# Rows spread to edges by TensorE from SBUF in place of GpSimd gathers, in the sum by source of a graph network

## The diff under test

x1 is written to SBUF as well as stored (`x1s`). For each of 496 slots (an edge tile against a block of 1024 nodes) ACT copies the block in another order (`xblk`), DVE makes a one-hot of the edges' rows (`turned_oneh`), PE multiplies the two, and DVE masks and reduces eight candidates to one row and adds it to `y_sum`, which holds the rows of all edges in SBUF. This runs 13 slot groups ahead of the groups. Equal sources are merged inside a tile of 128 edges only: the mask `tri` is 128 wide, and PE does 7 matmuls a group where it did 28. The scatter-adds go to two tables in turn, and each waits for the last but one, which went to the same table. Both tables are zeroed during the softmax, and node stage 1 loads both; PE adds them while it transposes. Some semaphores are merged, and the relative rows are stored to DRAM (`rel_t`) in the setup, to be loaded broadcast.

```diff
+TABLES = 2
+AHEAD = 13
+EXPAND_TO = SLOT_GROUPS - AHEAD - 1
...
-        sums_all = dram("sums_all", [CLEARS * CLEAR_ROWS, F])
+        sums = [dram(f"sums{k}", [CLEARS * CLEAR_ROWS, F]) for k in range(TABLES)]
+        rel_t = dram("rel_t", [SN, P], BF16)
...
-        node_loads = [[(xin, x), (ain, ft_t)], [(xin, x1_t), (ain, sums_all)], [(xin, x2_t), (ain, None)],
+        node_loads = [[(xin, x), (ain, ft_t)], [(xin, x1_t), (ain, sums[0]), (rin, sums[1])], [(xin, x2_t), (ain, None)],
...
# POOL
-                    for j in range(GJ):
-                        pool.indirect_dma_start(yg[b][:, j, :], None, table,
-                                                bass.IndirectOffsetOnAxis(ap=gidx[b][:, j:j + 1], axis=0)
-                                                ).then_inc(y_gathered[b], 16)
...
-                    if later(i, c, 1):
-
-                        pool.wait_ge(added, 16 * GJ * (2 * i + c))
-                    pool.nop(nofuse=True)
...
+            pool.memset(y_sum, 0.0).then_inc(y_zero, 1)
+            pool.memset(x1s[:, BLOCKS * P:(BLOCKS + 1) * P], 0.0).then_inc(y_zero, 1)
+            def sum_by_source():
+                pool.wait_ge(sums_zero, 16 * CLEARS * TABLES)
+                for n in range(GROUPS):
+                    pool.wait_ge(comb_sb, n + 1)
+                    pool.wait_ge(sidx_done, n + 1)
                     for j in range(GJ):
+                        t = n * GJ + j
+                        if t >= TABLES:
+                            pool.wait_ge(added[t % TABLES], 16 * (t // TABLES))
+                        pool.indirect_dma_start(sums[t % TABLES],
+                                                bass.IndirectOffsetOnAxis(ap=sidx[n % 2][:, j:j + 1], axis=0),
+                                                cmb[n % 2][:, j, :], None, compute_op=ALU.add
+                                                ).then_inc(added[t % TABLES], 16)
...
# ACT
+                def copy_blocks(i, c):
...
+                    if later(i, c, 2):
+                        act.wait_ge(expand_ps, 2 * i + c - 1)
+                    for j in range(SG):
+                        last = act.activation(xblk[b][:, j * P:(j + 1) * P].rearrange("p (f q) -> p q f", f=F),
+                                              x1s[:, bass.ds(at[j], P)].rearrange("p (q f) -> p q f", f=F), ACT.Copy)
+                    last.then_inc(blk_done, 1)
+
                 def step(i, c):
                     b = c % 2
                     n = 2 * i + c
+                    copy_blocks(i, c + AHEAD + 2)
                     act.wait_ge(comb_ps, n + 1)
                     if later(i, c, 2):
-                        act.wait_ge(added, 16 * GJ * (n - 1))
+                        for k in range(TABLES):
+                            act.wait_ge(added[k], 16 * landed(k, i, c - 1))
                     act.activation(cmb[b][:, :, :].rearrange("p a b -> p (a b)"),
                                    ps[3][:, 512 * b:512 * b + GJ * F], ACT.Copy).then_inc(comb_sb, 1)
...
# PE
+                    for j in range(SG):
+                        last = pe.matmul(ps[b][:, j * P:(j + 1) * P], turned_oneh[b][:, j * P:(j + 1) * P],
+                                         xblk[b][:, j * P:(j + 1) * P], start=True, stop=True)
+                    last.then_inc(expand_ps, 1)
+
+                for n in range(AHEAD + 1):
+                    expand(n)
+                for n in range(GROUPS):
+                    b = n % 2
+                    expand(n + AHEAD + 1)
                     pe.wait_ge(eq_done, n + 1)
-                    if later(i, c, 2):
+                    pe.wait_ge(y_done_all, min(GJ * (n + 1) + BLOCKS, SLOT_GROUPS * SG))
+                    if n >= 2:
                         pe.wait_ge(comb_sb, n - 1)
                     for t in range(GJ):
-                        for j in range(t, GJ):
-                            last = pe.matmul(ps[3][:, 512 * b + t * F:512 * b + (t + 1) * F],
-                                             eqm[b][:, EQ0[j] + t * P:EQ0[j] + (t + 1) * P], yg[b][:, j, :],
-                                             start=j == t, stop=j == GJ - 1)
+                        at = (n * GJ + t) * F
+                        last = pe.matmul(ps[3][:, 512 * b + t * F:512 * b + (t + 1) * F],
+                                         eqm[b][:, t * P:(t + 1) * P], y_sum[:, at:at + F], start=True, stop=True)
                     last.then_inc(comb_ps, 1)
...
-                pe.transpose(ps[0][:, 512 * par_:512 * par_ + P], ain[c % 2][:, g * P:(g + 1) * P],
-                             ident).then_inc(b_tps, 1)
+                pe.matmul(ps[0][:, 512 * par_:512 * par_ + P], ain[c % 2][:, g * P:(g + 1) * P], ident,
+                          start=True, stop=False)
+                pe.matmul(ps[0][:, 512 * par_:512 * par_ + P], rin[c % 2][:, g * P:(g + 1) * P], ident,
+                          start=False, stop=True).then_inc(b_tps, 1)
...
# DVE
+                    dve.tensor_scalar(turned_oneh[b], rel_row[b], sl_s[:, 0:1], None,
+                                      ALU.is_equal).then_inc(turned_done, 1)
+
+                def expand(i, c):
+                    if not inside(i, c, SLOT_GROUPS):
+                        return
+                    turned_one_hot(i, c + 1)
                     b = c % 2
                     n = 2 * i + c
-                    dve.wait_ge(sum_in[b], 48 * (nth(i, c) + 1))
+                    dve.wait_ge(expand_ps, n + 1)
+                    if later(i, c, 1):
+                        dve.wait_ge(red_done, n)
+                    dve.tensor_tensor(
+                        masked.rearrange("p (s f j) -> p s f j", s=SG, f=F),
+                        ps[b][:, :].rearrange("p (s f j) -> p s f j", s=SG, f=F),
+                        jmask[:, bass.ds(n * SG * PACK, SG * PACK)].rearrange("p (s j) -> p s j", s=SG)
+                        .unsqueeze(2).broadcast_to((P, SG, F, PACK)), ALU.mult).then_inc(masked_done, 1)
+                    dve.wait_ge(masked_done, n + 1)
+                    if later(i, c, 1):
+                        dve.wait_ge(y_done_all, SG * n)
+                    dve.tensor_reduce(red.rearrange("p (s f) -> p s f", s=SG),
+                                      masked.rearrange("p (s f j) -> p s f j", s=SG, f=F), AX, ALU.add
+                                      ).then_inc(red_done, 1)
...
+                    dve.wait_ge(red_done, n + 1)
+                    for j in range(SG):
+                        if j or later(i, c, 1):
+                            dve.wait_ge(y_done_all, SG * n + j)
+                        o = y_sum[:, bass.ds(at[j], F)]
+                        dve.tensor_tensor(o, o, red[:, j * F:(j + 1) * F], ALU.add).then_inc(y_done_all, 1)
...
                     if later(i, c, 2):
-                        dve.wait_ge(added, 16 * GJ * (n - 1))
+                        for k in range(TABLES):
+                            dve.wait_ge(added[k], 16 * landed(k, i, c - 1))
                     dve.tensor_tensor(sidx[b][:, :], kmd[:, :], kcf[b][:, :], ALU.add).then_inc(sidx_done, 1)
...
+                def step(i, c):
+                    expand(i, c + AHEAD)
+                    keys(i, c + 1)
+
+                turned_one_hot(0, 0)
+                dve.wait_ge(y_zero, 2)
+                dve.wait_ge(mask_done, 1)
+                for n in range(AHEAD):
+                    expand(0, n)
+                keys(0, 0)
+                expand_steps(dve, step)
```

More of the change, by code:

```diff
@@ L134, in build_program @@
         acc = arena[:, 0:(BLOCKS + 1) * P]
+        x1s = acc
         prm16 = arena[0:F, 0:F + F * P]
@@ L221, in build_program @@
         tile_of = lambda k: spare[k][:, 0:W]
+        krow = [t[:, 0:G].bitcast(I32) for t in ain]
+        eqm = [t[:, 0:G] for t in yout]
+        y_sum = extra[:, 0:COLS * F]
+        red = extra[:, COLS * F:COLS * F + SG * F]
+        turned_oneh, xblk = ([spare[2 * k + b] for b in range(2)] for k in range(2))
+        masked = spare[4]
+        rel_row = [spare[5 + b][:, 0:UNIT // 2].bitcast(BF16) for b in range(2)]
         dy = extra[:, 0:COLS * F].rearrange("p (t f) -> p t f", f=F)
@@ L265, in build_program @@
         ft_scattered = pair("ft_scattered")
[L267 to L271, removed]
+        sum_in, rel_in, added = pair("sum_in"), pair("rel_in"), pair("added")
+        y_zero, blk_done, turned_done, expand_ps, masked_done, red_done, y_done_all = (
+            sem(n) for n in ("y_zero", "blk_done", "turned_done", "expand_ps", "masked_done", "red_done", "y_done_all"))
+        first_in, row_made, counted, v_shift, v_ones, v_n, v_t, v_b, v_idx = (
+            sem(n) for n in ("first_in", "row_made", "counted", "v_shift", "v_ones", "v_n", "v_t", "v_b", "v_idx"))
+        v_rows, v_rel, v_cast, v_turned, v_off, slots_done, offs_in, src_in, type_in = (
+            sem(n) for n in ("v_rows", "v_rel", "v_cast", "v_turned", "v_off", "slots_done", "offs_in",
                              "src_in", "type_in"))
@@ L277, in build_program @@
```

(149 more changed lines are left out.)

81 lines of the change are left out of this document (29 added, 52 removed).

## What the kernel has to compute

```python
row, col = (edge_index[0], edge_index[1])   # src, dst
xr = x[row]
xc = x[col]
messages = jnp.einsum('eu,ev,uvw->ew', xr, xc, W_tp)
out = jnp.zeros((x.shape[0], D), dtype=x.dtype).at[row].add(messages)
return out @ weight.T + bias
...
x = _layernorm(x + _L0_gnn_ref(...), axis=-1)      # x1
x = _layernorm(x + _L1_gnn_ref(x, ...), axis=-1)   # x2
```

## The kernel as it stood

| what | value |
|---|---|
| time, three runs | 5783.68 us median (5776.15 to 5785.52) |
| the profiled execution's own time | 5792.06 us |
| span of the profiled execution | 5790.2 us |
| busy over the span | PE 62%, DVE 63%, ACT 26%, POOL 60% |
| last store of x1 issued at | 1573.43 us |
| 1680 to 2700 us (sum by source) | POOL 828.83 us busy, PE 545.06, DVE 237.41, ACT 11.84 |
| 2820 to 3300 us (mostly bilinear) | DVE 418.37 us busy, PE 331.39, POOL 280.36 |
| granted TensorE clock | 1.00 from 1680 to 2700 us, 0.92 from 2820 to 3300, 0.61 from 3640 to 3900 |

### Profiler output for the unedited kernel

The page is one execution under the profiler, slowest core; times in us unless marked ns, Lnnn a source line. Parts: engine busy times, 40 slices in busy tenths (PEclk is TensorE's granted clock), DMA queues, the critical chain, the costliest instruction groups (busy, mean ns, idle before and its releaser), DMA issues. The chain is left out here.

```text
span 5790.2 us, 55576 instructions
## 1 busy us (share of the span) xinstructions
PE 3566.4 (62%) x13227; PEld 2693.0 (47%) x13227; DVE 3668.4 (63%) x5658; ACT 1514.9 (26%) x3562; POOL 3499.0 (60%) x3049
## 2 busy tenths in 40 slices
PE   5888888888065555555477743445344453867586
PEld 2444444444065455555456533444244432767532
DVE  6999999999622222222299984564456675555688
ACT  3555555555200000000033320112011142222133
POOL 3777777776178888888755567771677404777100
PEclk9999999999999999999999875567656655565698
DMA  3111111111522222222211100004100131000022
GB/s 86 31 31 32 32 31 33 31 31 26 141 28 24 28 24 27 25 24 28 23 29 38 38 17 7 7 7 125 15 7 7 36 114 35 7 7 7 23 87 70
DMA packets 399247, 204.97 MB, mean 35 GB/s; under 512 B 139018, under 2 KB 372046, under 8 KB 399138
## 3 DMA queue, kind: packets, MB, share of 16 engines
q1 hardware_dynamic: 267314, 181.00, 11.0%
q0 software_dynamic: 131840, 22.92, 6.9%
HBM read 132.58 MB, written 51.85 MB: 32 GB/s over the span
## 5 line engine op out<-in xcount | busy, mean ns | idle before, releaser
L1013 PE MATMUL ps<-arena 128*128 128x128 f32 x2976 | 677.3, 420 | 734.7 <-DVE arena L1396 661.5
L973 PE MATMUL ps<-yg,extra 128*128 128x16 f32 x3136 | 678.2, 374 | 706.6 <-DMA yg<-x_t,gidx 706.2
L629 POOL DMA_INDIRECT extra<-x_t,srci x784 | 795.3, 1014 | 524.0 <-issue 524.0
L973 PEld LDWEIGHTS ps<-yg,extra 128*128 128x128 f32 x3136 | 673.1, 333 | 711.6 <-issue 546.7
L1013 PEld LDWEIGHTS ps<-arena 128*128 128x128 f32 x2976 | 628.9, 322 | 775.7 <-issue 775.7
L935 PE MATMUL ps<-edge_in,wl 17*128 17x512 f32 x784 | 704.4, 1076 | 43.1 <-DMA edge_in<-far_row 41.0
L610 POOL DMA_INDIRECT sums_all<-cmb,sidx x392 | 614.7, 1568 | 123.6 <-issue 118.8
L1413 DVE TENSOR_TENSOR arena<-arena,ps 128x128 f32 x1488 | 427.9, 288 | 360.6 <-PE ps L1013 183.9
L574 POOL DMA_INDIRECT xg<-in_x,xidx x392 | 457.2, 1166 | 310.8 <-DVE xp L1230 201.2
L1350 DVE TENSOR_TENSOR sidx<-kmd,kcf 128x7 int32<-128x7 f32 x56 | 9.7, 174 | 924.4 <-DMA sums_all<-cmb,sidx 924.4
L563 POOL DMA_INDIRECT ft_t<-fts,fidx x392 | 506.1, 1291 | 139.2 <-issue 117.6
(11 more groups left out here) (185 smaller groups left out, 6069.3 us busy)
## 6 DMA issues: line engine op xcount, KB each, us to landing
edge_in<-far_row SPq DMA_DIRECT2D x98, 256.0 KB
arena<-in_src_row SPq DMA_DIRECT2D x56, 448.0 KB, 3.6
x_t<-yout SPq DMA_DIRECT2D x42, 448.0 KB, 3.4
xin<-x_t SPq DMA_DIRECT2D x42, 448.0 KB, 4.7
ain<-arena SPq DMA_DIRECT2D x42, 448.0 KB, 5.0
extra<-x_t,srci POOLq DMA_INDIRECT x784, 2.4
edge_in<-x_t SPq DMA_DIRECT2D x28, 448.0 KB, 4.7
sums_all<-zero SPq DMA_DIRECT2D x44, 144.0 KB
```

Source lines behind the costliest of these rows:

```text
L629: pool.indirect_dma_start(dy[:, t, :], None, table, bass.IndirectOffsetOnAxis(ap=srci[:, t:t + 1], axis=0)).then_inc(d_gathered[n % QUEUE] ...
L973: last = pe.matmul(ps[3][:, 512 * b + t * F:512 * b + (t + 1) * F], eqm[b][:, EQ0[j] + t * P:EQ0[j] + (t + 1) * P], yg[b][:, j, :], start= ...
L1013: last = pe.matmul(ps[2][:, j * P:(j + 1) * P], oneh[b][:, j * P:(j + 1) * P], placed[b][:, j * P:(j + 1) * P], start=True, stop=True)
```

## On the chip

The kernel now needs 5.9% less time.

The kernel after took 5443.76 us in the median of eight runs (5437.53 to 5448.69), the kernel before 5783.36 us beside it (5776.15 to 5785.96): a ratio of 0.9413, 95% interval 0.9403 to 0.9423.

A forecast was written before the change was run, and what follows sets the result against it. POOL's queue was taken to bound the sum by source; 1573 + 110 + 805 would end it near 2488, about 380 us earlier than 2867, with some microseconds for the second table. Forecast 5410 us, range 5330 to 5530.

The forecast's parts named there:

- The main cause: Sum by source: POOL's queue sets the time; taking the gathers off it leaves 392 x 1.86 = 729 us of scatter-adds.
- The wait for the last but one: Scatter-adds on POOL: two issues take 3.7 us, a landing about 3.0 to 3.1, so the median wait is already over.
- The allowance: Scatter-adds on POOL: 2.0 to 2.1 us each for slower landings, 785 to 825 us in all.
- The other ground: Sum by source: the new path's broadcast loads share the DMA engines with the scatter-adds; no separate size given.
- The strongest way to the other side: Scatter-adds: the wait for the table exposes slow landings every time, making 5895 us; slower was given 0.04.
- The 5895 us forecast for two tables: Slow case of the scatter-adds: 6.6 us landings over two tables, 3.3 each; 392 x 3.3 + 110 = 1404 us against 1294.
- The price on DVE and the late start: DVE: about 7 us a slot group, 11 with keys per group; first scatter-add about 110 us after 1573.4, where it was 42.7.
- The term that was mis-sized: Second table: its zeroing, loads and matmuls were to cost some microseconds.
- the forecast 2488: End of the sum-by-source stage: 1573 + 110 + 805 = 2488, about 380 us earlier than 2867.

## Review

### Why the prediction was right

**The main cause.** POOL's queue set the time of the sum by source, and the gathers were what could leave it. The gain was forecast from that, and two runs show it from either side: the kernel before with only its gathers left out took 5381.5 us against 5799.8, and the kernel after with POOL's gathers put back in place of the spreading took 5771.0, 0.995 of the kernel before. From the first to the last scatter-add the time fell from 1247.5 to 829.6 us, 418 us; the rest of the kernel gave back about 70.

The Trainium skill, "Perfetto Trace Analysis", section "DMA Instruction — SWDGE (GPSIMD)", says that for a DMA whose descriptors GpSimd writes the profiler's end is the end of writing them and not that of moving the data. The traces agree: a scatter-add's row lasts 1.55 us, and it lands 3.1 us after its start in the median. That is why two prices had to be kept apart here, one for the queue and one for the wait.

**The wait for the last but one.** The prediction held that two issues of 1.86 us outlast a landing of 3.1 us, and allowed up to 2.1 us a scatter-add for landings that the new loads slow down, 785 to 825 us in all. Measured were 829.6, just above. The mechanism was right. The allowance came near partly by luck: one of its two grounds, landings of up to 6.6 us in the kernel before, is a misread row. The 6.6 us were a load of the sums by node stage 1; of the scatter-adds before, one in 392 took over 4 us, and the slowest 4.3. The other ground held: after the change 41 took over 5 us and the slowest 6.4, beside the broadcast loads of the keys and rows. They are not spread: all but one of the 61 over 4 us were the second or third scatter-add of a group, and POOL waited 107.9 us in 58 waits, about one a group. With the load of the rows cut from 256 KB to 512 bytes, such a landing took 4.18 us in the median and not 5.26, the waits fell to 62.3 us and the scatter-adds to 778.3.

The loads come at that moment because the same stream of work releases them. DVE writes a group's indices when earlier scatter-adds have landed (one such group at 2105.85 us), and SP waits for the indices before it issues its loads (from 2106.29 us on), so they go out while POOL issues the next scatter-adds (at 2106.45 us).

The Trainium skill, "DMA: Bandwidth & Descriptors", section "Issuing engines are not separate DMA queues", says that DMAs of all issuing engines run on the same 16 DMA engines and interleave. The narrow loads agree: a load that SP issues moved the landing of a transfer that POOL issues by about 1.1 us in the median.

**The strongest way to the other side** was that every landing would be waited for. It is a real price of the change, kept away by the second table: with all scatter-adds sent to one table, each waiting for the one before, the kernel took 6032.5 us, 233 more than before the change. The 5895 us forecast for two tables took the 6.6 us as the landing of every scatter-add. That figure was not a scatter-add's, and after the change a landing of over 5 us came about once in ten; POOL waited for one scatter-add in seven.

**The price on DVE and the late start.** Forecast were 7 us of DVE for a slot group and 110 us from the last store of x1 to the first scatter-add; measured were 6.25 and 98.6. The one-hot took 0.75 us, not 1.2, and the eight small adds 2.33, the low end. DVE stayed below POOL, busy 355 of 834 us.

**The term that was mis-sized** is the second table's "some microseconds". The stretch up to the last store of x1 grew by 24.5 us, and the zeroing of the second table in the softmax loop is about 20 of them: with that zeroing moved behind node stage 0 the last store was issued at 1572.0 us, where two runs beside it that keep it in the loop had 1590.9 and 1592.1. PE's matmuls there waited 65.7 us for the loop's loads after the change and 41.0 before. The rest stands ahead of the loop (the first of these matmuls started 3.1 us later) and in node stage 0, for which the prediction had no term. How much of it is noise stays open: the same loop with one zeroing took 1356.8 us from the first to the last matmul in the kernel before and 1347.0 in the kernel before without its gathers.

The stage ended at 2529.5 us, not at the forecast 2488: 24.5 us of it are this stretch, 24.6 the scatter-adds (829.6 against 805), 3.4 the last scatter-add and the step to the loads, and the shorter start took 11.4 back. Behind the stage the profiled execution was 10.7 us shorter than before, which is not shown to be the change's doing: three kernels with the same code there took 2929.3 to 2935.3 us from the first load of the sums on and not 2912.4 as in the kernel after, beside a kernel before that took 16 to 18 us longer than in the first comparison. One thing does go with the kernel: the 1176 gathers of the three destination passes took 944 ns in the median in the five kernels whose POOL does not gather in the sum by source, and 952 in the two where it does, 9.4 us in sum. Nothing in the change touches them, and why they were shorter stays open.

So the forecast of 5410 us was 34 us low, within its range. The path was right; the scatter-adds and the stretch ahead of them were each put about 25 us too low, and the shorter start and the end of the kernel gave 22 back.

### What to carry to other kernels

When one queue has no idle time, price a change by what it takes off that queue, and look at its waits again afterwards: a wait that cost 2.4 us because other work stood in front of it cost 114.5 us when that work was gone. Alternate between two targets where two issues (3.7 us here) outlast one landing (3.1). A transfer added to an earlier loop can delay that loop's own loads though the DMA engines are mostly idle there (14% busy in the softmax before; 144 KB more each turn cost about 20 us over 44 turns): price it there. And a landing time read over all transfers of a table mixes kinds: take it for the engine that issues the transfer in question.

### What the runs showed of the hardware that was not expected

A scatter-add of 128 rows of 64 bytes landed 3.1 us after its start in the median. With 704 KB of broadcast loads issued just behind its start it took about 5.3 us, and with 448 KB of them 4.2 to 4.4.

The same gathers by POOL took 1.07 us in the mean with the merge over seven tiles beside them and 0.97 us with the merge inside a tile (41 us over 392). In the kernel before, all 103 gathers of over 1.02 us ran beside DVE's wide compares, though not every gather beside them was long. Its timeline has:

```profile
2115.04 0.94 POOL L596 DMA_INDIRECT yg<-x_t,gidx  x1 [0.30 <-issue]
...
2134.48 1.15 DVE L1337 SCALAR_TENSOR_TENSOR extra<-arena,kcf,cst 128x896 f32<-128x896 int32 x1
2134.74 1.71 POOL L596 DMA_INDIRECT yg<-x_t,gidx  x1 [0.30 <-issue]
```

The 221 gathers for over half of whose time DVE was busy took 1.15 us in the mean, the 143 with no DVE work beside them 0.97. In the kernel before without its gathers the compares fall beside scatter-adds, and there 128 of these took 1.64 us and the 236 with no DVE work beside them 1.55. No run moved the compares alone, so that DVE is the cause is not shown.
